# Last attention layer of a nine-stage model: the filter of the scores written in five VectorE operations in place of eight

### What is the reference?

```python
scores = jnp.einsum('bhqd,bhkd->bhqk', q, k) / sqrt(64)     # 8 heads
# the filter:
int_scores = (jnp.abs(scores) * 1618.0).astype(jnp.int32)
mod9 = int_scores % 9
chaos = (mod9 == 0) | (mod9 == 3) | (mod9 == 6)
scores = scores * jnp.where(chaos, 1 / PHI, 1.0)
attn = softmax(scores)
attn = attn * (sin(C1 * attn) * exp(-(attn * attn) / PHI) + cos(C2 * attn))
out = einsum('bhqk,bhkd->bhqd', attn, v) ... @ Wo + bo
```

### Which lines change?

The filter of each slot is written with four operations and the maximum in place of seven and the maximum. Its first operation shifts by a sixth and rounds by adding the large constant; the second takes the constant and the magnitude away in one pass; the third compares with zero and scales; the fourth adds 1/8, multiplies by the scores in PSUM, both halves in one operation, and writes `probs`. The count of ordered operations per turn goes from 40 to 32.

```diff
--- before.py
+++ after.py
@@ -1274,7 +1274,7 @@
         block = ctx.enter_context(nc.Block())
         NQK = 8
         FIRST = 0
-        OWN, OWN_ACT = 10 * GS, GS
+        OWN, OWN_ACT = 8 * GS, GS
 
         @block.sync
         def _(sp):
@@ -1467,16 +1467,12 @@
 
                     f, w, l, p = fold[:, s, :], work[:, s, :], low[:, s, :], probs[:, s, :]
                     dve.wait_ge(folded, START + GS * g + s + 1)
-                    own_done(nc.vector.tensor_scalar(w, f, ROUND, ROUND, ALU.add, ALU.subtract))
-                    own_done(nc.vector.tensor_tensor(f, f, w, ALU.subtract))
-                    own_done(nc.vector.tensor_scalar(w, f, 0.0, None, ALU.is_ge))
-                    own_done(nc.vector.scalar_tensor_tensor(out=w, in0=f, scalar=1.0 / 3, in1=w, op0=ALU.is_lt, op1=ALU.mult))
-                    own_done(nc.vector.tensor_scalar(w, w, (1.0 / PHI - 1.0) / 8, 1.0 / 8, ALU.mult, ALU.add))
-                    for half in range(2):
-                        ins = nc.vector.tensor_tensor(probs[:, s, half * GT:(half + 1) * GT],
-                                                      bS[0:NT, s % 2, half, 0:GT], work[:, s, half * GT:(half + 1) * GT],
-                                                      ALU.mult)
-                    own_done(ins)
+                    own_done(nc.vector.tensor_scalar(w, f, 1.0 / 6, ROUND, ALU.add, ALU.add))
+                    own_done(nc.vector.scalar_tensor_tensor(out=w, in0=w, scalar=ROUND, in1=f, op0=ALU.subtract, op1=ALU.subtract))
+                    own_done(nc.vector.tensor_scalar(w, w, 0.0, (1.0 / PHI - 1.0) / 8, ALU.is_le, ALU.mult))
+                    own_done(nc.vector.scalar_tensor_tensor(
+                        out=p.rearrange("p (b m) -> p b m", b=2), in0=w.rearrange("p (b m) -> p b m", b=2),
+                        scalar=1.0 / 8, in1=bS[0:NT, s % 2, :, 0:GT], op0=ALU.add, op1=ALU.mult))
                     nc.vector.tensor_reduce(negmax[:, s, :], p.rearrange("p (n m) -> p n m", n=NH), AX, ALU.max,
                                             negate=True).then_inc(filtered, 1)
                 for s in range(GS):
```

### Where does the old version spend its time?

How to read it: one execution, slowest core, us unless ns; L and a number is a source line. 1 busy time by engine, 2 the same in 40 slices (tenths; PEclk the granted TensorE clock), 3 DMA queues, 4 the chain that set the end, 5 groups by cost and what they waited for, 6 DMA issues and landing times. The chain is left out here.

```text
span 8804.4 us, 88841 instructions
## 1 busy us (share of the span) xinstructions
PE 6051.3 (69%) x27714; PEld 4354.8 (49%) x27714; DVE 5115.3 (58%) x10701; ACT 3651.5 (41%) x9940; POOL 1153.7 (13%) x1212
## 2 busy tenths in 40 slices
PE   6888888888778882629997093647775666665456
PEld 5666766666556661516665082334443333433323
DVE  7999999999233332053335013238887666666746
ACT  4555565555323330112222022436665566566200
POOL 0000000000000006610001771000000000000375
PEclk6555565655555555555555555558887555555555
DMA  1000000000000001410000150000000000000022
GB/s 23 1 1 1 1 1 1 1 1 1 1 1 0 0 0 43 105 41 0 0 0 33 27 149 31 0 3 1 1 1 3 0 0 0 0 0 0 20 61 82
DMA packets 161165, 139.76 MB, mean 16 GB/s; under 512 B 95663, under 2 KB 140402, under 8 KB 158926
## 3 DMA queue, kind: packets, MB, share of 16 engines
q1 hardware_dynamic: 130990, 110.86, 4.5%
q0 software_dynamic: 29856, 25.02, 1.3%
HBM read 94.20 MB, written 41.11 MB: 15 GB/s over the span
## 5 line engine op out<-in xcount | busy, mean ns | idle before, releaser
L2780 PE MATMUL L0t_bW<-L0t_w,L0t_hidden 128*124 128x64 f32 (+1 forms) x2560 | 522.5, 386 | 120.8 <-ACT L0t_hidden L2825 120.8
L2780 PEld LDWEIGHTS L0t_bW<-L0t_w,L0t_hidden 128*124 128x124 f32 x2560 | 482.0, 290 | 185.2 <-ACT L0t_hidden L2825 132.8
L2337 ACT ACTIVATE L2f_probs<-L2f_probs,L2f_negmax 124x124 f32<-124x124 f32 x1024 | 316.4, 388 | 95.2 <-DVE L2f_negmax L2414 94.7
L2815 ACT ACTIVATE L0t_qk<-L0t_bP,L0t_inv 124x128 f32<-124x128 f32 x640 | 241.4, 377 | 274.3 <-PE L0t_bP L2728 273.9
L1412 ACT ACTIVATE L3a_probs<-L3a_probs,L3a_negmax 124x124 f32<-124x124 f32 x512 | 196.4, 385 | 254.0 <-DVE L3a_negmax L1480 254.0
L360 ACT ACTIVATE L1a_probs<-L1a_bS,L1a_negmax 124x124 f32<-124x124 f32 x512 | 178.3, 375 | 289.0 <-DVE L1a_negmax L395 289.0
L3083 POOL MEMSET L0z_xT<- 1x496 f32 x2 | 1.0, 506 | 2231.4 <-POOLq L60 2231.3
L2948 DVE TENSOR_REDUCE L0t_score<-L0t_prod 124x4 f32<-124x64 f32 (+9 forms) x640 | 289.7, 512 | 2.2
L2658 DVE TENSOR_TENSOR L0t_prod<-L0t_v,L0t_e 124x64 f32<-124x64 f32 (+9 forms) x640 | 286.1, 520 | 3.5 <-ACT L0t_e L2870 3.5
L2653 DVE TENSOR_TENSOR L0t_prod<-L0t_qk 124x64 f32<-124x64 f32 (+9 forms) x640 | 284.2, 516 | 2.2
L2961 DVE TENSOR_REDUCE L0t_o<-L0t_prod 124x64 f32<-124x64 f32 (+9 forms) x640 | 278.3, 508 | 0.1
(11 more groups left out here) (798 smaller groups left out, 16453.1 us busy)
## 6 DMA issues: line engine op xcount, KB each, us to landing
L1f_w<-in_L1f_w SPq DMA_DIRECT2D x188, 128.0 KB, 2.1
L3f_w<-in_L3f_w SPq DMA_DIRECT2D x93, 195.0 KB
L0f_w<-in_L0f_w SPq DMA_DIRECT2D x140, 128.0 KB, 2.1
L1f_sorted<-L1f_zeros SPq DMA_DIRECT2D x4, 1527.5 KB, 10.8
L1f_xs<-L1f_sorted SPq DMA_DIRECT2D x47, 130.0 KB, 2.5
L0f_sorted<-L0f_zeros SPq DMA_DIRECT2D x4, 1137.5 KB, 8.4
L0f_xs<-L0f_sorted SPq DMA_DIRECT2D x35, 130.0 KB, 2.4
L0t_frames<-in_L0t_frames SPq DMA_DIRECT2D x8, 532.0 KB, 13.6
```

Source lines behind the costliest of these rows:

```text
L2337: ins = nc.scalar.activation(p, p, ACT.Exp, bias=negmax[:, s % 2, n, e:e + 1])
L2780: mm = nc.tensor.matmul(region(k), hidden[:, k % 2, m, cols(k // 2)], w2[:, m, 0:width(k)], start=False, stop=(m == 1), skip_group_check=True)
L2815: nc.scalar.activation(qk[:, u, k, :], pair[0:NT, k % 2, at:at + 2 * D], ACT.Copy, scale=inv[:, 0, k:k + 1])
```

### How long did it take before?

| | |
|---|---|
| median of 3 runs | 8824.83 us (8824.64 to 8825.79) |
| profiled execution, its own time | 8806.3 us |
| its span | 8804.4 us |
| mean granted TensorE clock | 0.562 |
| busy in the span: TensorE, VectorE, ScalarE | 6051.3, 5115.3, 3651.5 us |
| this layer, 6841 to 8176 us of the span | 1335 us, clock 0.54 |
| busy in it: TensorE, VectorE, ScalarE | 819.8, 866.7, 812.0 us |

### What was expected?

VectorE alone was taken to pace the filters, with a slot falling to 5.03 us, still above ScalarE's 4.1. 1.94 us x 4 slots x 16 turns = 124 us; 8,825 - 124 = 8,701 us, range 8,686 to 8,722.

### Faster or slower?

Run time went down by 1.7%.

| | before | after |
|---|---|---|
| first comparison, median (4 runs each) | 8825.31 us (8824.64 to 8828.56) | 8670.59 us (8667.24 to 8679.62) |
| ratio, 95% interval | | 0.9826 [0.9809, 0.9843] |
| profiled execution, its own time | 8806.3 us | 8667.24 us |
| its span, granted clock | 8804.4 us, 0.562 | 8665.4 us, 0.566 |
| VectorE busy in the span | 5115.3 us | 4991.4 us |

The kernel is 154.7 us faster; 8,701 was forecast, with a range of 8,686 to 8,722. The two traces differ by less, 139.0 us of span, and 137.9 of these lie in the changed layer, which starts at 6819.0 us in the one trace and at 6818.0 in the other.

What follows compares the result with a forecast made beforehand.

Steps and rivals of the forecast that it cites:

- The main cause of the gain: Filters, paced by VectorE alone: two operations fewer save 1.94 us per slot, 124 us over 4 slots and 16 turns.
- The fused operation: Filter's PSUM read: one operation replaces two halves of 1.25 us together, at 1.2 to 1.3 us; slot 5.03 us.
- The step that failed: Behind the last slot's exponentials: values, normalising and damping follow in unchanged order, so the whole saving arrives there.
- the term that was put at 10 to 15 us: Changed layer: allowance for TensorE's granted clock moving in shorter turns and earlier scores meeting the previous turn's projection.
- The other side that was named: Filter's fused PSUM operation at 3.3 us eats all the saving, about 8,832 us; within 0.2%: 0.02, slower: 0.02.
- the rival: Same case: fused operation with three-dimensional PSUM operand far slower than its halves, 3.3 instead of 1.25 us.
- the earlier scores collide with the projection of the turn before: Between turns: scores due earlier could meet the previous turn's projection; shares the 10 to 15 us allowance.

### Why the prediction came out too high

**The main cause of the gain was forecast rightly.** It was said that VectorE paces the filter stage alone, that taking out one two-operand and one single-operand operation of 992 columns saves 1.94 us per slot, and that all of it reaches the last slot's exponentials. Of the 139.0 us between the two traces 127.9 are the filters: they fall from 451.0 to 323.1 us, in place of the forecast 124, and ScalarE's wait for the maxima falls from 254.0 to 124.8 us. With the two operations put back on an unused buffer, the filters take 446.8 us again and the kernel 8791.5 us, beside 8811.0 of the kernel before. One reading was loose and cost nothing: the four filters were said to start 6.98 us apart, but the third starts 7.29 us after the second, with the residual's 0.41 us between them; the 28.2 us for all four are right.

**The fused operation was priced a little too high.** Two PSUM reads of 496 columns took 1.25 us together, and one operation over both was put at 1.2 to 1.3 us. It takes 1.188 us, the same as its like from SBUF (1.192), and the step of a slot is 4.97 us and not 5.03: 4 us over the layer. The Trainium skill, in "VectorE: DVE Perf Modes", section "The TRN2 errata", gives (N + 151) / 0.96 ns for an fp32 `tensor_tensor` addition, which is 1,191 ns for 992 columns, an estimate by that page. The trace agrees, with 1,192 ns for such an addition; the two `scalar_tensor_tensor` operations, which the formula doesn't name, took 1,192 ns from SBUF and 1,188 with one operand in PSUM.

**The step that failed is the tails.** The prediction took everything behind the filters as unchanged and left 10 to 15 us for the clock of TensorE and for scores that come due earlier. The tail of a turn, from VectorE's first damping operation to the first filter of the next turn, has work of TensorE in it that runs at either of two speeds (eight transposes took 1.88 us ahead of the clock's rise and 1.03 behind it), and its length depends on where the granted clock rises from 1.2 to 2.4 GHz: 24.2 us where it is high from about the 11th us on, 25.6 where from the 16th, 27.6 where from the 22nd, 28.5 where it doesn't rise. The kernel before mixes these, 26.26 us on the mean in its first trace and 25.68 to 27.65 in three more; in the new kernel's shorter turns it rose at the 16th us in all 15 tails of one trace and in 14 of another, though these two traces reached the layer 12 us apart. Over the layer that is 10 us against the first trace of the kernel before, 31 us against the slowest and 2 us against the fastest, so the term that was put at 10 to 15 us can reach 31. That it follows from the turn's length and not from the new operations is shown by padding, which leaves the new operations in place: with both operations put back the tails were a mixture again (24.2 to 28.5 us); with 1.22 us added in each slot the tails fell to 24.2 us, and the layer grew by 55.8 us where VectorE's sum gave 78; with 0.2 us added they went back to a mixture, and the layer grew by 23.7 us where the filters had grown by 15.6. Each of these is the reading of one trace. Why a given length settles at one place and another does not was not settled here. The Trainium skill, in "TensorE: Matmul & The Clock Gate", Part 1, says that the default state is throttled and that activity releases it, and that what the gate watches is free-running and doesn't restart with the kernel. That the same kernel's tails differ from turn to turn and from run to run agrees with it.

**The range leaned on three runs that happened to agree.** 8824.6 to 8825.8 us looked like a spread of 1.2 us. Thirty-four runs of the same kernel in all comparisons, and its first profiled run at 8806.3 us, lay between 8776.6 and 8840.4 us, four of them on one chip between 8776.6 and 8834.2. Four traces put the spread in two places: in the layer's tails (385.3 to 414.7 us) and in the stages ahead (the layer starts at 6797.4 to 6822.9 us). From the traced run, 8806.3 us, the forecast saving of 124 would have given 8,682 us, and the traced run after took 8667.2: of these 15 us, 4 are the filters and 10 the tails. The timed runs of the kernel before in the first comparison, some 19 us slower than the traced one, have no trace, so how their 155 us split beyond the 128 is open; 128 of filters and 31 of tails, as against the slowest trace, would be enough, and a later start of the layer can have its part. Two comparisons measured the change at 155 and 149 us.

**The other side that was named did not occur.** An operation on a three-dimensional PSUM operand far slower than its halves was the rival; at 1.188 us it is faster than the two halves were. Nor did the earlier scores collide with the projection of the turn before: ScalarE's wait for them is 3.2 us in the whole layer, against 1.8 before.

### What carries over to other kernels?

Where one engine runs back to back and others wait for it, its durations add up to the gain, and a fused operation can be priced from the row of its like. Behind that, ask whether a stage follows in the same loop in which TensorE's granted clock rises: its length can then change with the period of the loop, in either direction (here a tail took 24.2 to 28.5 us), and a gain of that kind can go again with the next small edit. A few runs that agree closely don't bound a kernel whose stages have such tails; a second and third profile does more for the range.

### What did the runs show of the hardware that was not expected?

- A two-tensor fp32 operation of 124 x 992 with one operand in PSUM over two banks took 1,188 ns, one with both in SBUF 1,192 ns.
- The same loop body held one length for many turns (75.09 to 75.11 us for ten turns in a row) or, in the kernel before, went through 81.7, 83.1 and 85.1 us within one execution, with filters of 28.2 us in each; what differed was the place at which the granted clock rose.
- Adding 78 us of VectorE work to the path lengthened the layer by only 55.8 us (1259.5 to 1315.3), because TensorE's clock rose near the 11th us of 14 of the 15 tails in place of the 16th; the kernel as a whole took 8716.3 us in place of 8670.6.
